# A four-layer graph kernel: third stage written out round by round, first stage's convolution computed as (A x) W

## The diff under test

In the third stage the engine loops of all five engines are replaced by Python loops, so that all rounds are written out, and small instructions that only carried a wait (`carry_wait`) go. In the first stage the first convolution multiplies the normalized x by A first, and both weight products then have the weights as the loaded operand and 512 columns; the result comes out transposed, so that the transposition of h1 and the row biases go, and ScalarE applies relu with the bias. The second norm is applied by VectorE (subtract and multiply) in place of ScalarE, ahead of its statistics of the next group. In ScalarE's third stage the copy of L x moves from behind three heads' exponentials to behind two. The diff, cut to its core (SyncE's and ScalarE's rounds are written out in the same way):

```diff
-            "a_psum": ("a_xt_psum", "a_u1_psum", "a_h1_psum", "a_h1t_psum", "a_u2_psum", "a_h2_psum"),
+            "a_psum": ("a_xt_psum", "a_ax_psum", "a_h1_psum", "a_u2_psum", "a_h2_psum"),
             "a_norm1": ("a1_stats", "a1_moments"),
-            "a_dve": ("a_x_half", "a_h1", "a_h2", "a_x1", "a2_stats", "a2_moments"),
-            "a_act": ("a_xn", "a_xt", "a_u1", "a_h1t", "a_u2"),
-            "a_out": ("a_x1n", "a_x1t"),
+            "a_dve": ("a_x_half", "a_h2", "a_x1", "a2_stats", "a2_moments", "a_x1n"),
+            "a_act": ("a_xn", "a_xt", "a_ax", "a_h1", "a_u2"),
+            "a_out": ("a_x1t",),
             "a_pool1": ("a1_var", "a1_rstd", "a1_neg_mean", "a1_shift", "a_x_bias"),
-            "a_pool2": ("a2_var", "a2_rstd", "a2_neg_mean", "a2_shift"),
+            "a_pool2": ("a2_var", "a2_rstd"),
...
-        def loop_bank(s):
-            return psum[:, s, :]
+        def out_bank(s):
+            return psum[:, s % 2, :]
 
         def neigh_bank(s):
-            return psum[:, LANES + s % 2, :]
-
-        columns_bank, out_bank = psum[:, 6, :], psum[:, 7, :]
+            return psum[:, 2 + s % 2, :]
+
+        ax_bank, h1_bank, columns_bank, x1n_bank = (psum[:, k, :] for k in range(4, 8))
...
-            def scale_and_shift(tag, s, n):
+            def inverse_deviation(tag, s, n):
 
                 k = of_norm(tag, s)
                 pool.wait_ge(*at(tag + "_moments", s, n))
                 nc.gpsimd.tensor_tensor(rstd[:, k, :], moments[:, k, :, 1], eps_tile[:], ALU.add).then_inc(rises(tag + "_var", s), 1)
                 pool.wait_ge(*at(tag + "_var", s, n))
                 nc.gpsimd.tensor_tensor(rstd[:, k, :], rstd[:, k, :], half_neg[:], ALU.pow).then_inc(rises(tag + "_rstd", s), 1)
+
+            def shift_by_mean(tag, s, n):
+
+                k = of_norm(tag, s)
                 nc.gpsimd.tensor_tensor(shifts[:, k, :], zeros[:], moments[:, k, :, 0], ALU.subtract).then_inc(rises(tag + "_neg_mean", s), 1)
                 pool.wait_ge(*at(tag + "_neg_mean", s, n))
                 nc.gpsimd.tensor_tensor(shifts[:, k, :], shifts[:, k, :], rstd[:, k, :], ALU.mult).then_inc(rises(tag + "_shift", s), 1)
@@ -504,14 +503,15 @@
             def wide_group(j, s):
                 s2, n2 = group_at(j, s, -1)
                 if exists(s2, n2):
-                    scale_and_shift("a2", s2, n2)
+                    inverse_deviation("a2", s2, n2)
                 s1, n1 = group_at(j, s, 3)
                 if exists(s1, n1):
-                    scale_and_shift("a1", s1, n1)
+                    inverse_deviation("a1", s1, n1)
+                    shift_by_mean("a1", s1, n1)
...
-                    carry_wait_pool(56 + s3 % SLOTS)
                     scatter(s3, 0, 3)
...
-            with pool.Fori(0, AJ - 2) as j:
+            for j in range(1, AJ):
                 for s in range(LANES):
-                    one_round(j + 1, s)
-            for s in range(LANES):
-                one_round(AJ - 1, s)
+                    one_round(j, s)
...
-            def carry_wait(k=0):
-
-
-                V.tensor_copy(waiting[:, k:k + 1], ones[:, 0:1])
...
             def wide_group(j, s):
-                si, ni = group_at(j, s, 0)
-                if exists(si, ni):
-                    dve.wait_ge(*at("a_x_half", si, ni))
-                    dve.wait_ge(*at("a_h1_psum", si, ni))
-                    V.tensor_tensor(squares(wide(si, 11)), squares(loop_bank(si)), over_groups(neg_b1), ALU.max).then_inc(rises("a_h1", si), 1)
                 s2, n2 = group_at(j, s, -1)
                 if exists(s2, n2):
                     dve.wait_ge(*at("a_h2_psum", s2, n2))
-                    V.tensor_tensor(squares(wide(s2, 11)), squares(loop_bank(s2)), over_groups(neg_c2), ALU.max).then_inc(rises("a_h2", s2), 1)
+                    dve.wait_ge(*at("a_x_half", s2, n2))
+                    V.tensor_tensor(squares(wide(s2, 11)), squares(out_bank(s2)), over_groups(neg_c2), ALU.max).then_inc(rises("a_h2", s2), 1)
                     dve.wait_ge(*at("a_h2", s2, n2))
                     V.tensor_tensor(wide(s2, 0), wide(s2, 0), wide(s2, 11), ALU.add).then_inc(rises("a_x1", s2), 1)
+                so, no = group_at(j, s, -2)
+                if exists(so, no):
+                    dve.wait_ge(*at("a2_rstd", so, no))
+                    k = of_norm("a2", so)
+                    for b in range(WIDE):
+                        last = V.tensor_scalar(squares(wide(so, 6))[:, b, :], squares(wide(so, 0))[:, b, :], moments[:, k, b, 0:1], rstd[:, k, b:b + 1],
+                                               ALU.subtract, ALU.mult)
+                    last.then_inc(rises("a_x1n", so), 1)
+                if exists(s2, n2):
                     dve.wait_ge(*at("a_x1", s2, n2))
                     wide_stats("a2", s2, n2, squares(wide(s2, 0)))
...
-                    if not (isinstance(nx, int) and nx < 2):
-                        dve.wait_ge(*at("a_x1n", sx, nx - 1))
                     V.scalar_tensor_tensor(wide(sx, 0), wide(sx, 2), 0.5, wide(sx, 11), ALU.mult, ALU.add).then_inc(rises("a_x_half", sx), 1)
...
-                    carry_wait(1)
                     group_moments(2, "c3_moments")
...
                 si, ni = group_at(j, s, 0)
                 if exists(si, ni):
-                    act.wait_ge(*at("a_h1t_psum", si, ni))
-                    A.copy(wide(si, 4), columns_bank).then_inc(rises("a_h1t", si), 1)
+                    act.wait_ge(*at("a_u2_psum", si, ni))
+                    A.copy(wide(si, 6), neigh_bank(si)).then_inc(rises("a_u2", si), 1)
+                su, nu = group_at(j, s, 1)
+                if exists(su, nu):
+                    act.wait_ge(*at("a_h1_psum", su, nu))
+                    A.activation(wide(su, 4), h1_bank, ACT.Relu, bias=col_b[:, 0:1]).then_inc(rises("a_h1", su), 1)
                 so, no = group_at(j, s, -2)
                 if exists(so, no):
-                    normalized("a2", so, no, squares(wide(so, 0)), squares(wide(so, 6)), "a_x1n")
-                su, nu = group_at(j, s, 1)
-                if exists(su, nu):
-                    act.wait_ge(*at("a_u1_psum", su, nu))
-                    A.copy(wide(su, 6), neigh_bank(su)).then_inc(rises("a_u1", su), 1)
+                    act.wait_ge(sem("a_x1t_psum", so), no)
+                    b0 = batch_at(so, no)
+                    A.copy(states[:, 1:, bass.ds(b0, WIDE)].rearrange("p n b -> p b n"), squares(x1n_bank)).then_inc(rises("a_x1t", so), 1)
                 if exists(sx, nx):
                     act.wait_ge(*at("a_xt_psum", sx, nx))
                     A.copy(wide(sx, 4), columns_bank).then_inc(rises("a_xt", sx), 1)
-                if exists(si, ni):
-                    act.wait_ge(*at("a_u2_psum", si, ni))
-                    A.copy(wide(si, 6), neigh_bank(si)).then_inc(rises("a_u2", si), 1)
-                if exists(so, no):
-                    act.wait_ge(sem("a_x1t_psum", so), no)
-                    b0 = batch_at(so, no)
-                    A.copy(states[:, 1:, bass.ds(b0, WIDE)].rearrange("p n b -> p b n"), squares(out_bank)).then_inc(rises("a_x1t", so), 1)
+                    act.wait_ge(*at("a_ax_psum", sx, nx))
+                    A.copy(wide(sx, 6), ax_bank).then_inc(rises("a_ax", sx), 1)
...
-                for h in range(HEADS - 1):
+                for h in range(HEADS - 2):
                     exps(h)
                 if g0:
                     act.wait_ge(*done("c_xp_psum", s0, n0))
                     A.copy(lap_x, psum[:, 5, :]).then_inc(marks("c_xp"), 1)
-                exps(HEADS - 1)
+                for h in range(HEADS - 2, HEADS):
+                    exps(h)
...
-            def loop_and_neigh(s, loop, neigh, done):
-
-                for b in range(WIDE):
-                    T.matmul(squares(loop_bank(s))[:, b, :], squares(wide(s, 4))[:, b, :], W[loop][:], start=(b == 0), stop=False, skip_group_check=True)
-                    last = T.matmul(squares(neigh_bank(s))[:, b, :], squares(wide(s, 4))[:, b, :], W[neigh][:], start=(b == 0), stop=True,
-                                    skip_group_check=True)
-                last.then_inc(rises(done, s), 1)
-
-            def neighbours(s, done):
-                T.matmul(loop_bank(s), adj_t[:], wide(s, 6), start=False, stop=True, skip_group_check=True).then_inc(rises(done, s), 1)
-
+            pe.wait_ge(sem("l0_loaded"), 16 * 6)
             def wide_group(j, s):
                 si, ni = group_at(j, s, 0)
                 su, nu = group_at(j, s, 1)
@@ -1317,41 +1283,34 @@
                 so, no = group_at(j, s, -2)
                 if exists(si, ni):
                     pe.wait_ge(*at("a_h1", si, ni))
-                    if exists(su, nu):
-                        pe.wait_ge(*at("a_xt", su, nu))
-                    transposes(columns_bank, squares(wide(si, 11)), rises("a_h1t_psum", si))
+                    if exists(so, no):
+                        pe.wait_ge(*at("a_h2", so, no))
```

(101 more changed lines are left out.)

## What the kernel has to compute

```python
def _graph_conv(x, adj, w_loop, w_neigh, b):
    loop = einsum('bnd,dh->bnh', x, w_loop)
    neigh = einsum('nm,bmh->bnh', adj, einsum('bnd,dh->bnh', x, w_neigh))
    return loop + neigh + b

# layer 1: two graph convolutions
h = relu(_graph_conv(x, adj, w1_loop, w1_neigh, b1))
h = relu(_graph_conv(h, adj, w2_loop, w2_neigh, b2))
return (x + h) * 0.5
# layer 2: an LSTM-like recurrence over the 128 nodes (scan)
# layer 3: spectral convolution with L_norm from adj's largest eigenvalue, attention, feed-forward
xp = einsum('mn,bnf->bmf', L_norm, x)
x1 = relu(layernorm(xp @ Wc + bc)) + x
o  = softmax(mask(q k^T / sqrt(hd))) v, 4 heads
x2 = layernorm(x1 + o @ Wo + bo)
return layernorm(x2 + gelu(x2 @ W1 + b1) @ W2 + b2)
# layer 4: one shared expert, and the best 2 of 8 experts for each token
return shared + routed
```

## Baseline

| stretch | us | PE busy | DVE busy | ACT busy | POOL busy | granted TensorE clock |
|---|---|---|---|---|---|---|
| whole span | 2197.5 | 1851.5 | 1425.9 | 1332.0 | 1012.2 | 0.951 |
| first stage, 30 to 270 us | 240.00 | 219.61 | 156.99 | 188.26 | 135.85 | 0.99 |
| second stage, 320 to 665 us | 345.00 | 228.84 | 177.29 | 161.32 | 44.26 | 0.92 |
| third stage, 665 to 1610 us | 945.00 | 850.46 | 736.57 | 685.37 | 536.88 | 0.97 |
| routed experts, 1610 to 2100 us | 490.00 | 486.10 | 276.53 | 256.89 | 258.11 | 0.99 |

### Profiler output for the unedited kernel

The page is one execution under the profiler, slowest core; times in us unless marked ns, Lnnn a source line. Parts: engine busy times, 40 slices in busy tenths (PEclk is TensorE's granted clock), DMA queues, the critical chain, the costliest instruction groups (busy, mean ns, idle before and its releaser), DMA issues.

```text
span 2197.5 us, 47985 instructions
## 1 busy us (share of the span) xinstructions
PE 1851.5 (84%) x14264; PEld 1492.3 (68%) x14264; DVE 1425.9 (65%) x6271; ACT 1332.0 (61%) x3437; POOL 1012.2 (46%) x1534
## 2 busy tenths in 40 slices
PE   5999876676658999989898989999669999999960
PEld 4777644444446776767776767777559999999960
DVE  4666645555547887878787878887635655655536
ACT  3888744444447777767677777777435545545520
POOL 4556411111114655656555656566435555555540
PEclk9999989999969999999999999999879999999985
DMA  2222150000000111111111111111132222222269
GB/s 64 68 67 76 48 134 0 0 0 0 0 1 26 36 38 33 40 38 41 42 40 33 40 32 39 40 40 31 35 94 78 63 74 77 66 71 76 67 257 403
DMA packets 122608, 132.33 MB, mean 60 GB/s; under 512 B 20161, under 2 KB 100417, under 8 KB 118337
## 3 DMA queue, kind: packets, MB, share of 16 engines
q1 hardware_dynamic: 102128, 93.58, 13.8%
q0 software_dynamic: 16896, 35.16, 4.7%
q10 hardware_dynamic: 3408, 1.48, 0.3%
HBM read 67.43 MB, written 62.73 MB: 59 GB/s over the span
## 4 chain that ended last, share of the span: by engine, by line
PE 35%; issue 21%; POOL 20%; DVE 12%; ACT 6%; DMA 2%; POOLq 0%; SPq 0%; DVEq 0%
PE psum L1622 11%; PE psum L1614 11%; POOL routed_rows L560 9%; POOL rstd L551 4%; PE psum L1386 3%; PE psum L1287 3%; DMA room<-routed_out 2%; POOL rstd L495 2%; ACT room L1164 2%; ACT room L1168 2%; DVE room L762 2%; DVE room L760 2%; DVE room L767 2%; POOL room L576 1%; POOL rstd L547 1%
## 5 line engine op out<-in xcount | busy, mean ns | idle before, releaser
L613 POOL DMA_INDIRECT routed_out<-room,row_token x272 | 264.5, 972 | 73.0 <-issue 61.7
L560 POOL DMA_INDIRECT routed_rows<-routed,row_idx x256 | 254.3, 993 | 64.5 <-issue 61.4
L1622 PE MATMUL psum<-room 128*128 128x128 f32 x2176 | 253.9, 275 | 0.0
L1622 PEld LDWEIGHTS psum<-room 128*128 128x128 f32 x2176 | 250.9, 192 | 1.7
L1614 PE MATMUL psum<-room 128*128 128x256 f32 x1088 | 242.1, 381 | 0.0
L1287 PE MATMUL psum<-ident,room 128*128 128x128 f32 x1408 | 199.7, 281 | 48.0 <-ACT room L1116 19.6
L1277 ACT ACTIVATE room<-psum,room 128x256 f32<-128x256 f32 x544 | 228.0, 470 | 17.1 <-PE psum L1614 11.1
L1386 PEld LDWEIGHTS psum<-room,gate_v 128*128 128x128 f32 x768 | 102.6, 202 | 188.8 <-DVE room L767 186.9
L1614 PEld LDWEIGHTS psum<-room 128*128 128x128 f32 x1088 | 205.5, 191 | 26.7
L1287 PEld LDWEIGHTS psum<-ident,room 128*128 128x128 f32 x1408 | 161.8, 144 | 78.5 <-issue 26.7
L502 POOL TENSOR_TENSOR starts<-ones 128x1 f32<-128x1 f32 x100 | 19.9, 199 | 420.8 <-DVE routed L860 243.8
(11 more groups left out here) (244 smaller groups left out, 4517.2 us busy)
## 6 DMA issues: line engine op xcount, KB each, us to landing
routed<-routed_rows SPq DMA_DIRECT2D x136, 132.0 KB, 2.2
room<-routed_out SPq DMA_DIRECT2D x16, 1024.0 KB, 17.2
room<-in_x SPq DMA_DIRECT2D x32, 256.0 KB, 3.0
x_scratch<-room SPq DMA_DIRECT2D x32, 256.0 KB, 3.0
room<-x_scratch SPq DMA_DIRECT2D x32, 256.0 KB, 2.9
y_scratch<-room SPq DMA_DIRECT2D x32, 256.0 KB, 2.3
states<-y_scratch SPq DMA_DIRECT2D x8, 1024.0 KB, 13.6
out<-states SPq DMA_DIRECT2D x8, 1024.0 KB, 15.8
```

What stands on the lines that cost most here:

```text
L560: pool.indirect_dma_start(routed_dram, bass.IndirectOffsetOnAxis(ap=row_idx[:, s % SLOTS, b, k:k + 1], axis=0), routed[:, s % SLOTS, b, :] ...
L613: pool.indirect_dma_start(parts_dram, bass.IndirectOffsetOnAxis(ap=row_token[:, s, a:a + 1], axis=0), squares(tile(s, 11))[:, a, :], None) ...
L1622: last = T.matmul(squares(bank(s, 1))[:, a, :], squares(tile(s, 12 + c))[:, a, :], tile(s, 6 + 3 * (a // 2))[:, c * P:(c + 1) * P], start= ...
```

## A guess before measuring

TensorE was taken as the bound, busy about nine tenths of the third stage and 220 of 240 us in the first; 2198.4 - 29 (turns) - 5 (copy) - 16 (first stage) = 2148 us, 8 in 10 within 2126 to 2172.

## Timing with the edit

The kernel now needs 2.9% less time.

The changed kernel takes 2134.33 us (median of four runs, 2129.91 to 2136.55) against 2198.39 us; the ratio is 0.9705, 95% interval 0.9689 to 0.9722. That is 64 us faster, where 50 us were forecast.

A forecast was written before the change was run, and what follows sets the result against it.

The forecast's parts named there:

- The turns of the loop: Third stage: five turns between the loop's six passes, 5.9 us each; written out, all 29 us leave the path.
- The waits carried by small instructions: Third stage: the small carrying copies on VectorE are nearly hidden, so dropping them gives nothing.
- The copy of L x: Third stage: moved two exponentials earlier, it ends TensorE's 0.6 us wait a round; 5 of 16.3 us counted.
- The first stage: First stage: TensorE's work falls 0.5 us a group, 16 us in 32 groups; neither ScalarE nor VectorE becomes the limit.
- the chain over two rounds: First stage, adverse case: chain sets a group at 9 us, 48 us longer, 2212 us in all; slower given 0.04.

## Review

### Why the prediction was right, and where its steps missed

The kernel went from 2198.4 to 2134.3 us (ratio 0.9705); 2148 us were forecast, with a range, 2126 to 2172 us, that holds the time. The main cause is the loop of the third stage: its five turns took 29.9 us that are gone, and next to it the first stage, 22.9 us shorter.

**The turns of the loop: right, 29 us forecast, 29.9 measured.** The rounds that already stood outside the loop were read as the pace of all, and so it came: 28 rounds take 779.2 us instead of 814.5, of which 29.9 us are turns.

What a turn is, the prediction left open. With TensorE alone put back into the loop the kernel took 2161.3 us, 25 us of the gain gone; with the four other engines in the loop and TensorE written out it took 2154.4 us. In a turn TensorE stood still for 3.2 to 3.4 us though its inputs were there, and ran the next four products at the lower clock (0.50 in that window), 3.8 us for 1.9. The other engines' turns alone cost about 14 us, of which some 5 show beside TensorE's, since all turns together took 29.9 us and TensorE's alone 24.8. In each of TensorE's standstills the DMA records have one load of 16 KB of instructions, which ends 1.6 to 1.8 us ahead of the next product; with TensorE in the loop there are 82 such loads, with its rounds written out 72. So code is loaded anew at each turn, where the rounds written out are loaded without a standstill. That TensorE stands still because of this load is likely, but not shown: no run has a pass that needs no load.

The Trainium skill, page "Advanced Engine Details and Errata", section "Control Flow Timing", gives about 108 ns for a compare-and-branch. The trace has 3.2 to 3.4 us of standstill at each turn, so by that figure the branch itself can be only a small part of it. The same page of the Trainium skill, section "ISA Cache", gives TensorE an instruction store of 128 KB, in lines of 16 KB with 256 instructions each. By it the store holds 128 / 16 x 256 = 2048 instructions (an estimate from that page), and a pass of four rounds, 2024 matmul and weight-load records and 112 of the engine's sequencer in the trace, is a little too long for it. The trace agrees in so far as the loads come in blocks of 16 KB and one comes at each turn; that the length of the pass is the reason is only argued.

**The waits carried by small instructions: wrong.** They were called nearly hidden, worth nothing. With them alone put back the changed kernel took 2140.9 us (ratio 0.9742 against 0.9705), about 7 us more by the times and 8 by the ratios, and a round 27.98 instead of 27.82 us. With the first stage's 7 us it is one of the two main gaps in the sum. They stand between VectorE's statistics and what GpSimd, ScalarE and TensorE wait for, and a full round has no slack there for 0.14 us of VectorE at a time.

**The copy of L x: near in number, by luck.** 5 us were forecast out of the steady wait of 0.6 us a round. Put back alone it cost about 4 us, inside the intervals, so the runs do not secure its size. The steady wait did vanish (16.3 to 1.0 us), but in its place TensorE waits longer for the last exponentials (9.5 to 29.7 us), and a round takes 27.82 us with the copy in either place: the step that counted 5 us out of this wait missed. What the copy gives lies in the stage's first rounds, where TensorE has no shared expert's products to fill in: 62.3 us with the copy back, and 61.0 with it in its new place and the same granted clock of 0.84, about 1 us. The changed kernel's own execution took 58.7 us there, at 0.89.

**The first stage: too small, and for too simple a reason.** The step was: TensorE's work falls by 0.5 us a group, and no other engine becomes the limit, so 16 us. A group fell from 7.49 to 6.86 us, 0.63, and with the faster drain the stage ended 22.9 us sooner. TensorE's busy time did fall from 166.4 / 24.0 = 6.9 to 166.8 / 26.2 = 6.4 us a group. But that alone would not have been seen: the new convolution with the second norm left on ScalarE, between the copy of u2 and the relu, took 2169.3 us, and its first stage ended at 283.9 us, later than the 276.7 us of before. The norm alone moved to VectorE, with the old convolution, took 2211.7 us (ratio 1.0064) and ended the stage at 291.7 us. Only both end it at 253.9. The prediction named the chain over two rounds (statistics on VectorE, power on GpSimd, normalization on ScalarE, transposes on TensorE) as the danger, and it is just that chain that each half runs into: the convolution alone leaves both norms in ScalarE's queue, and TensorE waits 26.7 us of 180 for the second; the norm alone lengthens the queue of VectorE, which still has the old h1 (6.8 us busy a group, 5.1 before, 5.7 after), so that statistics, shifts and ScalarE's copy of the transposed h1 come late in turn, and TensorE waits 22.4 us of 180 for that copy. The two losses and the joint gain are measured; which link of the chain binds in each half is read from the waits, and other orders of the queues were not tried. Together, VectorE gives up h1 for the norm, and ScalarE gives up a norm for the relu.

The forecast sum, 29 + 5 + 16 = 50 us, misses by 14 us: 7 by the first stage, 7 to 8 by the carried waits and 1 by the turns, less what the copy fell short of its 5 us. The rest goes with the clock of the stage's first rounds and the scatter of the runs.

### What to carry to other kernels

Where some rounds of a loop stand written out in the same trace, their pace against the loop's is the price of the turns, without a model; look at what the densest engine does just behind a turn, since a standstill there costs its clock too. A change of an engine's work in a tight pipeline isn't priced by that engine's busy time alone: ask which queue each other half-step lengthens, since two moves that lose 7 and 15 us each can gain 23 together. A wait that vanishes from one line has to be looked for on the next. And before a short stretch of two executions is compared, their granted clocks in it have to be: here 0.80 to 0.89 made up to 5 us of 6.

### What was not expected of the hardware

VectorE's second norm takes 1.11 us for its four squares in half of the groups and 2.06 to 2.21 us in the others. The timeline of the kernel after, VectorE and then GpSimd (start us, us), shows when:

```profile
155.62 2.21 DVE L653 TENSOR_SCALAR room<-room,moments,rstd 128x128 f32<-128x128 f32 x4
...
162.09 1.11 DVE L653 TENSOR_SCALAR room<-room,moments,rstd 128x128 f32<-128x128 f32 x4
```

```profile
155.70 1.26 POOL L515 TENSOR_TENSOR room<-room,down_w 128x512 f32<-128x512 f32 x1
...
162.31 1.01 POOL L490 TENSOR_TENSOR rstd<-rstd,half_neg 128x4 f32<-128x4 f32 x1
...
163.72 1.27 POOL L515 TENSOR_TENSOR room<-room,down_w 128x512 f32<-128x512 f32 x1
```

The slow one lies beside GpSimd's sum of 512 columns, the fast one doesn't, and the difference is nearly the 1.26 us of that sum. From 60 to 240 us all 12 slow ones lie beside such a sum and none of the fast ones does; nearly all of the fast ones lie beside GpSimd's power on 4 columns, and neither is slowed. The Trainium skill, page "SBUF — State Buffer", section "Who interferes with whom", says that GpSimd and VectorE share a pair of ports, and that an instruction of VectorE in its two-port mode and one of GpSimd block each other in full, not in part. The trace agrees for the sum: 1.1 us more beside an instruction of 1.26 us. It does not for the power: 1.01 us beside a norm of 1.11 us, both at their usual length. That the norm runs in the two-port mode is not shown.
